# One decoder layer: the order of sends, loads and waits at both ends of the attention

## The diff under test

In step 1 the first pair of maxima goes out before the loads of x and of weights, and the last four x chunks of batch two's ring go out behind the copies of three heads. The load of unit 1's V weights moves behind the first head's copy of step 0. The early dense block of step 16 waits for one chunk at each of its first eight groups of products, where it had waited for all eight at its start. In step 17 the flip of the last maxima comes before the values on TensorE, and their high half before the output of a dense block on ScalarE.

```diff
@@ -312,10 +312,10 @@
             if has(s, -1) and not (isinstance(s, int) and s == 1):
                 stack_head(s - 1, 1 - par, 3)
             if isinstance(s, int) and s == 1:
-                for n in range(C + XR, B * C):
-                    load_x(n)
                 sp.wait_ge(bias_rows_stored, 32)
                 sp.wait_ge(bias_in, 32)
+
+                place_m(0, 0, 0)
             if isinstance(s, int) and s in (UNITS - 2, UNITS - 1):
 
                 if s == UNITS - 2:
@@ -325,9 +325,9 @@
                     load_x(B * C + (s - (UNITS - 2)) * C // 2 + n)
             if works(s, 1) and not (isinstance(s, int) and s == 0):
                 load_w(s + 1, K)
-            if works(s, 1):
+            if works(s, 1) and not (isinstance(s, int) and s == 0):
                 load_w(s + 1, V)
-            if has(s, -1):
+            if has(s, -1) and not (isinstance(s, int) and s == 1):
                 place_m(s - 1, 1 - par, 0)
             if has(s, 0):
                 if not (isinstance(s, int) and s == 0):
@@ -338,6 +338,11 @@
                 wait(sp, qk_done, s * 2 + 2)
                 for j in range(HG if isinstance(s, int) and s == 0 else HG - 1):
                     stack_head(s, par, j)
+                    if isinstance(s, int) and s == 0 and j == 0:
+                        load_w(1, V)
+                if isinstance(s, int) and s == 1:
+                    for n in range(C + XR, B * C):
+                        load_x(n)
                 if isinstance(s, int) and s == 0:
 
                     for half in (HI, LO):
@@ -486,10 +491,10 @@
                     source = o_ps if isinstance(s, int) and s == 1 else proj[1 - par]
                     nc.scalar.activation(v_t[:, :], source[:, :], ACT.Identity,
                                          bias=bias_of(s - 1, V)).then_inc(v_t_done, 1)
+                if j == 0 and has(s, -2):
+                    m_hi(s - 2, 1)
                 if j == 0 and isinstance(s, int) and s == UNITS + 1:
                     early_out(UNITS, V)
-                if j == 0 and has(s, -2):
-                    m_hi(s - 2, 1)
                 if j == 2 and has(s, -1):
                     m_hi(s - 1, 0)
                 if has(s, -2):
@@ -760,7 +765,11 @@
                         wait(pe, (qk_done, v_t_done)[kind], (s * 2, s)[kind])
                     if kind == Q:
 
-                        pe.wait_ge(x_done, 3 * C if early is not False and early >= 0 else (batch + 1) * C)
+                        if early is False or early < 0:
+                            pe.wait_ge(x_done, (batch + 1) * C)
+                if isinstance(s, int) and s == UNITS and kind == Q and pair == 0:
+
+                    pe.wait_ge(x_done, 2 * C + c + 1)
                 last = nc.tensor.matmul(proj[(par + kind) % 2][:, :], w_half[a][:, kind, c, :],
                                         x_half[b][:, batch, c, :], start=(n % (3 * C) == 0),
                                         stop=(n % (3 * C) == 3 * C - 1))
@@ -847,11 +856,13 @@
                         pe.wait_ge(stack_ready, 32 * s)
                     score_piece(h, j, 1 - par, 0)
                     score_piece(h, j, 1 - par, 1)
+                if j == 0 and isinstance(s, int) and s == UNITS + 1:
+                    flip_m(UNITS - 1, 1)
                 if has(s, -2 if j else -3):
                     values((s - 2) * HG + j - 1, (j - 1) % HG, par if j else 1 - par, s)
                 if isinstance(s, int) and s == UNITS + 2 and j == 0:
                     project(UNITS + 1, 1, 0, range(2 * 3 * C, 2 * 3 * C + 12))
-                if j == 0 and has(s, -2):
+                if j == 0 and has(s, -2) and not (isinstance(s, int) and s == UNITS + 1):
                     flip_m(s - 2, 1)
                 if j == 2 and has(s, -1):
                     flip_m(s - 1, 0)
```

## The program it belongs to

```python
def attn(x, w_qkv, b_qkv, w_out, b_out):          # 32 heads of 32, x is (2, 512, 1024)
    q, k, v = split(x @ w_qkv.T + b_qkv)
    scores = q @ k.T / sqrt(32) + slope[h] * (position - 511)
    attn = softmax(where(causal, scores, -1e9))
    return (attn @ v) @ w_out.T + b_out

def xattn(text, features, Wq, bq, Wk, bk):        # features = ctx_4096, (2, 1024, 1024)
    Q = text @ Wq + bq
    K = features @ Wk + bk
    return softmax(Q @ K.T / sqrt(1024)) @ features

def ffn(x, W_gate, W_up, W_down):                 # 3584 wide
    return (silu(x @ W_gate.T) * (x @ W_up.T)) @ W_down.T

x = layernorm(x + attn(x, ...))
x = layernorm(x + xattn(x, ctx_4096, ...))
x = layernorm(x + ffn(x, ...))
```

## Baseline

| | us |
|---|---|
| median of 3 runs | 1505.54 (1505.31 to 1507.99) |
| the profiled execution | 1505.56 |
| its span in the profile | 1503.8 |
| TensorE busy | 1483.3 (99%) |
| VectorE busy | 659.8 (44%) |
| ScalarE busy | 624.2 (42%) |
| GpSimd busy | 318.1 (21%) |
| a head's copy of 128 KB to `stack`, issue to landing | 2.4 (median of 192) |

### Profiler output for the unedited kernel

How to read it: one execution, slowest core, us unless ns; L and a number is a source line. 1 busy time by engine, 2 the same in 40 slices (tenths; PEclk the granted TensorE clock), 3 DMA queues, 4 the chain that set the end, 5 groups by cost and what they waited for, 6 DMA issues and landing times.

```text
span 1503.8 us, 23197 instructions
## 1 busy us (share of the span) xinstructions
PE 1483.3 (99%) x7991; PEld 1090.0 (72%) x7991; DVE 659.8 (44%) x1281; ACT 624.2 (42%) x957; POOL 318.1 (21%) x266
## 2 busy tenths in 40 slices
PE   8899999999989999999999999999999999999998
PEld 6788888888877888888888884444478844444786
DVE  5577777777866477612234554321200041212012
ACT  4576767677765333332244332311133222111332
POOL 6343444444652343444000000000000000000000
PEclk9999999999999999999999999999999999999999
DMA  8554545546536222332233221222212223222122
GB/s 251 163 150 115 148 128 128 148 117 160 161 87 242 95 84 84 98 126 98 71 98 90 85 78 57 84 84 70 84 56 75 79 70 140 81 73 84 56 71 98
DMA packets 67038, 160.37 MB, mean 107 GB/s; under 512 B 9668, under 2 KB 10948, under 8 KB 66940
## 3 DMA queue, kind: packets, MB, share of 16 engines
q1 hardware_dynamic: 66394, 158.41, 35.2%
q10 hardware_dynamic: 576, 1.05, 0.2%
HBM read 124.44 MB, written 8.52 MB: 88 GB/s over the span
## 4 chain that ended last, share of the span: by engine, by line
PE 94%; issue 1%; DVE 0%; ACT 0%; POOL 0%; POOLq 0%; DVEq 0%; ACTq 0%
PE bank L1880 26%; PE bank L764 18%; PE bank L1291 14%; PE bank L1924 13%; PE bank L1591 12%; PE bank L812 3%; PE bank L786 2%; PE bank L775 2%; PE bank L1936 1%; PE bank L1609 0%; PE bank L885 0%; PE bank L877 0%; PE bank L1313 0%; PE bank L1305 0%; PE bank L1618 0%
## 5 line engine op out<-in xcount | busy, mean ns | idle before, releaser
L1880 PE MATMUL bank<-x2t_hi,gu 128*128 128x512 f16 x896 | 339.6, 379 | 0.0
L1880 PE MATMUL bank<-x2t_lo,gu 128*128 128x512 f16 x896 | 339.6, 379 | 0.0
L764 PE MATMUL bank<-t_hi,w_hi 128*128 128x512 f32 x408 | 170.8, 419 | 3.4 <-POOL t_lo L428 3.4
L625 DVE CUSTOM_DVE_ANT_0 biased_scores<-bank,diagonal 128x512 f32<-128x512 f32 (+3 forms) x256 | 120.2, 488 | 102.7 <-PE bank L775 89.4
L1880 PEld LDWEIGHTS bank<-x2t_hi,gu 128*128 128x128 f16 x896 | 87.7, 98 | 105.5 <-issue 0.5
L1880 PEld LDWEIGHTS bank<-x2t_lo,gu 128*128 128x128 f16 x896 | 87.7, 98 | 105.1
L1924 PE MATMUL bank<-wd,h_hi 128*128 128x512 f32 x416 | 162.2, 390 | 0.0
L1924 PE MATMUL bank<-wd,h_lo 128*128 128x512 f32 x416 | 161.9, 389 | 0.0
L764 PE MATMUL bank<-t_lo,w_hi 128*128 128x512 f32 x408 | 161.5, 396 | 0.0
L764 PE MATMUL bank<-t_hi,w_lo 128*128 128x512 f32 x408 | 160.8, 394 | 0.0
L1790 DVE SCALAR_TENSOR_TENSOR gated<-bank,gated 128x512 f32<-128x512 f32 x56 | 38.7, 692 | 245.3 <-PE bank L1880 245.3
(11 more groups left out here) (176 smaller groups left out, 2432.4 us busy)
## 6 DMA issues: line engine op xcount, KB each, us to landing
gu<-in_gate_up SPq DMA_DIRECT2D x56, 512.0 KB, 3.5
stack<-qk SPq DMA_DIRECT2D x192, 128.0 KB, 2.4
w_raw<-in_wqkv SPq DMA_DIRECT2D x46, 512.0 KB, 4.0
dw_raw<-in_dense SPq DMA_DIRECT2D x42, 512.0 KB, 3.5
ctx_raw<-in_ctx SPq DMA_DIRECT2D x64, 256.0 KB, 2.6
wd_raw<-in_down SPq DMA_DIRECT2D x56, 256.0 KB, 2.6
att_t_scratch<-att_t SPq DMA_DIRECT2D x16, 256.0 KB, 4.2
resid<-in_x SPq DMA_DIRECT2D x2, 2048.0 KB, 9.7
```

The lines of the kernel that those rows point to most:

```text
L625: last = nc.vector.tensor_tensor_reduce(out=biased_scores[:, lo:lo + width], in0=score[k][:, lo:lo + width], in1=diagonal[:, T - width:T], ...
L764: last = nc.tensor.matmul(proj[(par + kind) % 2][:, :], w_half[a][:, kind, c, :], x_half[b][:, batch, c, :], start=(n % (3 * C) == 0), sto ...
L1880: last = nc.tensor.matmul(bank[:, :], gu[:, p, g, c, :], x2t_half[half][:, b, c, :], start=(c == 0 and half == HI), stop=(c == C - 1 and h ...
```

## Measured

Run time stayed within half a per cent, down by 0.44%.

The changed kernel takes 1497.74 us (median of 6; 1497.24 to 1501.61) where the kernel before takes 1505.42 us (median of 6). The ratio is 0.9956, 95% interval 0.9945 to 0.9968: faster by 0.44%. The medians differ by 7.7 us, the spans of the two profiled executions by 7.5 us (1503.8 and 1496.3).

A forecast was written before the change was run, and what follows sets the result against it. TensorE, busy 99% of the span, was taken to bound the kernel; 4.3 + 1.7 + 1.2 - 1.0 + 3.4 + 1.7 - 0.7 = 10.6 us of gain gave 1495.0 us, range 1492.5 to 1500.0.

The forecast's parts named there:

- the opening's four terms: Attention's start: 4.3 us maxima wait gone, 1.7 us low clock gone, 1.2 us from the V load, 1.0 us new wait against.
- Step 16: First dense block, needing one chunk at its first product: 3.4 us wait and 1.7 us low clock go, 0.7 us charged.
- The maxima ahead of the loads: Opening: low maxima sent ahead of 2 MB land near 43.5 us, before TensorE asks at about 44 us; 4.3 us goes.
- The low clock behind the pause goes: Opening: with the 4.3 us wait goes the clock of 0.79 over 8.2 us behind it, another 1.7 us.
- About 1 us of new wait: Opening: unit 1's stacked heads, wanted about 6 us sooner behind two weight blocks, cost about 1 us.
- I count 1.2 of the 1.7 us: Opening: moving unit 1's V load behind the first head saves 1.2 us of the 1.7 us stacked-head wait.
- The last maxima ahead of a block's output: Attention's last steps: no wait of TensorE stands there, so the gain is 0.
- The feared stalls: Late x chunks and the earlier flip stall, eating the gain and 3 us more: 1508.5 us; slower by over 0.2%: 0.02.

## Afterwards

### Why the prediction was right in direction and too large by 3 us

The prediction gave 1495.0 us (1492.5 to 1500.0) by a sum of 10.6 us; measured are 1497.74 us and 7.7. It was 3.6 us too large for the opening (steps 1 and 2) and 0.5 us too small for the last steps of the attention. Of the opening's four terms one held, so that the time lies in the range is owed to the range's width.

Two marks are used below: the flips of row maxima on TensorE, of which the first is in step 1 (flip 1) and another opens step 16.

**The main cause of the gain.** TensorE no longer waits for all eight chunks at the start of step 16. That is worth 4.7 us by the traces and 4.1 us by the medians, of 7.7: with it alone the kernel took 1500.81 us against 1504.88, and with it alone undone 1503.49 against 1505.44. The time from step 16's flip to the end is 1086.5 and 1086.6 us in the two traces that have the old wait and 1081.4 to 1081.9 us in the six that don't, whatever the opening looks like.

**Step 16: right.** The forecast was 3.4 us of wait and 1.7 us of low clock, less 0.7 us for weights and masks that would be wanted sooner: 4.4 us. 4.7 us came with this change alone. No wait for weights or masks is seen: in the changed kernel TensorE is busy through all 28 us from 412 to 440 us. Why it is 4.7 us and not the whole 5.1 is open.

**The maxima ahead of the loads: right.** The low maxima are sent at 40.77 us (40.74 before), now ahead of 2 MB of loads; they land before TensorE asks at 44.01 us, and the 4.3 us wait is gone.

**"The low clock behind the pause goes": failed.** The granted clock was 0.79 over the 8.2 us from 44.0 us on, which costs (1 - 0.79) x 8.2 = 1.7 us. In the changed kernel it is 0.89 over those 8.2 us and 0.90 over the next 7.8: 0.9 + 0.8 = 1.7 us, all of it back. The Trainium skill (TensorE: Matmul & The Clock Gate, Part 1: The HAM clock gate) says that throttled is the resting state and activity lifts it; these rows agree.

**"About 1 us of new wait" for unit 1's heads (their copies into `stack`): undersized.** It is 2.28 us, and with its low clock 4.0 us. I had counted two weight blocks ahead of the heads, and not how much they delay: the copies issued from 40 to 60 us take a median of 4.8 us to land, and 2.5 us when the two blocks are cut to an eighth. With 1 MB of x more ahead, the wait was 6.34 us and the kernel took 1502.04 us. By the Trainium skill (DMA: Bandwidth & Descriptors, Queues, rings and completion order) each DMA engine consumes the descriptors of one ring in order. By that, bytes ahead are time, and these landing times agree.

**"I count 1.2 of the 1.7 us" for the V load behind the first head: failed.** The wait moved from the first head (1.74 us) to the second (1.44 us), and flip 1 stands at 37.73 us against 37.71. With this load alone put back the kernel took 1498.02 us, 0.3 us from the changed one and well inside the interval.

**The last maxima ahead of a block's output: as forecast, about nothing.** The prediction saw no wait of TensorE there; one of 0.64 us for exponentials stood at 451.04 us, and it shrank to 0.39. It was not run alone. Behind step 16's flip the kernels that differ in it, with the same chunk wait, are 0.1 to 0.5 us apart.

**The feared stalls did not come.** In the changed kernel TensorE has no wait for a chunk of x and none at the earlier flip; the new wait comes from the weights, which had stood ahead of the heads all along.

The opening's sum was 4.3 + 1.7 + 1.2 - 1.0 = 6.2 us. Without the 1.2, with 1.3 us more wait and with 1.7 us of low clock it is 2.0 us; the traces show 2.6. Of the difference 0.3 us is a wait for the second pair's low maxima that has gone, and 0.3 us is not assigned. With the wait for all eight chunks alone put back, and so the opening's gain (with the last maxima's) alone left, the medians differ by 2.0 us, but the interval of the ratio is 0.9976 to 1.0004. So that the opening gains is read from the traces, one execution each: 414.9 us on average at step 16's flip in three with its order (in one of them the V load is at its old place) and 417.6 in two with the old.

What holds the opening is one stream of transfers from SyncE, and every reordering that was tried handed its lateness to the next that stands behind. With unit 2's weights moved behind a head the head's wait went, and the second pair's maxima were 2.56 us late (1500.42 us). With these weights cut to an eighth in place, the wait went without that, and a ScalarE wait of 3.00 us for another copy showed. Which bytes of the first 60 us could be spared or brought earlier is open; it was not tried.

### What to carry to other kernels

A wait for a small transfer is often a wait for the bytes ahead of it. Before pricing a reordering, list each transfer that now stands behind more bytes, and charge it the whole delay plus the low clock that a pause brings. Splitting one wait for many pieces into one for each was the safer gain here, where the pieces are already made in the order of use: the rest of the kernel kept its times.

### What the runs showed of the hardware

Two sends of 4 KB issued from 40.0 to 41.4 us behind 2 MB in flight reached TensorE only at 48.44 us; with less ahead the same sends, issued at the same time, were in by 44.01.

In the eight traces the lower clock followed some of TensorE's pauses for heads, maxima and chunks and not others. Behind the pauses of 1.11, 1.27, 1.30, 1.35, 1.44, 1.74 and 1.78 us the products go on at about 0.4 us each; behind those of 2.21, 2.28, 2.56, 2.58, 2.70, 3.43, 3.44, 4.30, 4.94 and 6.34 us the granted clock is lower, down to 0.64 over the 8.2 us that hold the one of 4.94. Where unit 1's first head was 0.9 us later (2.28 us of wait in place of 1.35), 1.7 us of low clock came with it.

Traces with the same instructions up to flip 1 (the first flip of row maxima on TensorE) differ there by over 2 us: 37.73 us in the changed kernel, 39.70 with unit 2's weights behind a head and 40.09 with the wait for all eight chunks put back, by the wait for the second head (1.44, 2.21 and 2.58 us) and, in the windows of the latter two, a granted clock of 0.83 from 30 to 40 us. I had not expected how fully this is paid back: in the last of them the next wait was 1.35 us in place of 2.28, without low clock, and at step 16 it was 0.5 us from the changed kernel.
